# Signs of the weights turned two at a time, their sums on VectorE, the second norm in two parts

### Which function is being tuned?

```python
def _layernorm(x, axis=-1, eps=1e-5):
    m = jnp.mean(x, axis=axis, keepdims=True)
    v = jnp.var(x, axis=axis, keepdims=True)
    return (x - m) / jnp.sqrt(v + eps)

def _L0_attn_ref(x):                  # q = k = v, 16 heads of 64, causal
    qkv = x.reshape(B, S, H, hd).transpose(0, 2, 1, 3)
    q = k = v = qkv
    w = jnp.einsum('bhqd,bhkd->bhqk', q, k) / jnp.sqrt(jnp.asarray(hd, x.dtype))
    w = jnp.where(causal[None, None, :, :], w, mask_value)
    w = jax.nn.softmax(w, axis=-1)
    out = jnp.einsum('bhqk,bhkd->bhqd', w, v)
    return out.transpose(0, 2, 1, 3).reshape(B, S, D)

def _L0_ffn_ref(x, w1, b1, w2, b2):   # w1 is 4096 x 1024, w2 1024 x 4096
    def _binarize(w):
        alpha = jnp.mean(jnp.abs(w), axis=1, keepdims=True)
        return alpha * jnp.sign(w)    # in value
    h = jnp.einsum('bsd,hd->bsh', x, _binarize(w1)) + b1
    h = jax.nn.gelu(h, approximate=False)
    return jnp.einsum('bsh,dh->bsd', h, _binarize(w2)) + b2

x = x + _layernorm(_L0_attn_ref(_layernorm(x)))
x = x + _layernorm(_L0_ffn_ref(_layernorm(x), w1, b1, w2, b2))
```

### Which lines change?

Signs are now written by ScalarE as one-byte numbers, and two neighbouring columns are read as one two-byte word, so that a tile needs four transposes instead of eight and VectorE copies 512 two-byte words without a cast. Each pair of signs stays together, so the columns of a feature chunk are every second element: the rows of w1 and the bias come in another order, the second norm writes its columns in that order (it reads every second element), and the matmuls read the signs with a step of two bytes. All sums of absolute values are on VectorE; ScalarE's 32 absolute-value passes go. `x1` is split: the residual alone (`x1`), then its statistics (`x1s`), and the planner takes statistics and residuals of the attention's result ahead of other tile work; its allowance for VectorE's backlog and its prices are altered.

```diff
-        open_ = [i for i, t in enumerate(tiles) if stage_of[t] < 4][:4]
-        for i in open_:
+        open_ = [i for i, t in enumerate(tiles) if stage_of[t] < 5][:4]
+        for early, i in [(True, i) for i in open_ if tiles[i][0] == "st"] + [(False, i) for i in open_]:
...
+            if early and st > 1:
+                continue
...
-                if at > pe + 0.1 or dve > pe + 0.5 or (w >= 2 and spot(sc_at)):
+                if at > pe + 0.1 or dve > pe + 1.3 or (w >= 2 and spot(sc_at)):
...
                 order.append(("x1", w, n % 4))
-                ready[t] = power(vector(ready[t], 3.1) + 0.1)
+                ready[t] = vector(ready[t], 1.45) + 0.1
                 stage_of[t] = 2
                 return True
...
+                order.append(("x1s", w, n % 4))
+                ready[t] = power(vector(ready[t], 1.75) + 0.1)
+                stage_of[t] = 3
+                return True
...
-                pe += 0.55
+                pe += 0.3
                 uses[b] += 1
-                banks[b] = vector(pe + 0.2, 0.7) + 0.1
+                banks[b] = vector(pe + 0.2, 0.45) + 0.1
...
             if (turned >= i - 3 and LOAD_AT + LOAD * (i + 1) <= pe and act <= pe + GATE
-                    and (i % 2 or dve <= pe + 1.2)):
+                    and dve <= pe + 1.3):
                 order.append(("w1a", i) if i < 32 else ("w2a", (i - 32) // 4, i % 4))
-                act = max(act, pe) + (1.95 if i % 2 else 0.92)
+                act = max(act, pe) + 0.92
+                vector(pe, 1.21)
...
+    w1_rows = w1_in.rearrange("(c i) p d -> c (i p) d", i=2).rearrange("c (q e) d -> c e q d", e=2)
...
-    w1r = sb("w1r", [P, 32, 8, P], SIGN)
-    w2r = sb("w2r", [P, 32, D], SIGN)
+    w1r = sb("w1r", [P, 32, 4, P, 2], SIGN)
+    w2r = sb("w2r", [P, 16, D, 2], SIGN)
+    w1w = w1r.rearrange("p h c r e -> p h (c r e)").bitcast(BF16)
+    w2w = w2r.rearrange("p k d e -> p k (d e)").bitcast(BF16)
...
-    sw = [xn2f[1][:, 2 * i:2 * i + 2, :].rearrange("p a q -> p (a q)") for i in range(4)]
+    sw = [xn2f[1][:, i, :].bitcast(SIGN) for i in range(4)]
+    sww = [xn2f[1][:, i, :] for i in range(4)]
...
-                        mm = pe.matmul(ps_f[b], w1r[:, hc, c, :],
+                        mm = pe.matmul(ps_f[b], w1r[:, hc, c // 2, :, c % 2],
...
-                                       w2r[:, k, 512 * dh:512 * (dh + 1)],
+                                       w2r[:, k // 2, 512 * dh:512 * (dh + 1), k % 2],
...
-                    for a in range(8):
+                    for a in range(4):
                         tr = pe.transpose(ps_fb[b][:, P * a:P * (a + 1)],
-                                          sw[hc % 4][:, P * a:P * (a + 1)], ident)
+                                          sww[hc % 4][:, P * a:P * (a + 1)], ident)
...
-                    if hc % 2:
-                        act.activation(sw[hc % 4], w1raw[hc % 4], AF.Abs,
-                                       accum_out=alpha1[:, hc:hc + 1]).then_inc(s_w1a, 1)
-                        act.wait_ge(s_w1a, hc // 2 + 1)
-                    act.activation(sw[hc % 4], w1raw[hc % 4], AF.Sign).then_inc(s_w1s, 1)
+                    act.activation(sw[hc % 4], w1raw[hc % 4], AF.Sign, saturate=False).then_inc(s_w1s, 1)
                     if 1 <= hc < 29:
                         act.wait_ge(s_w1s, hc)
-                        act.wait_ge(s_w1r, (hc + 1) // 2)
+                        act.wait_ge(s_w1r, hc)
                         load_w1raw(hc + 3)
...
+                elif name == "x1s":
+                    w, t = ev[1:]
+                    n = 4 * w + t
                     dve.wait_ge(s_x1, n + 1)
-                    mean_and_variance(xr[i % NX], mv2[t], ve2[t], s_ve2)
+                    mean_and_variance(xr[TILE[("st", n)] % NX], mv2[t], ve2[t], s_ve2)
...
-                    dve.tensor_scalar(out=xn[:, :, t, 1:P + 1],
-                                      in0=xr[i % NX].rearrange("p (a c) -> p a c", c=P),
+                    dve.tensor_scalar(out=xn[:, :, t, 1:P + 1].rearrange("p (c e) q -> p c e q", e=2),
+                                      in0=xr[i % NX].rearrange("p (c q e) -> p c e q", q=P, e=2),
...
-                    dve.tensor_copy(w1r[:, hc, :, :].rearrange("p c q -> p (c q)"), ps_fb[b], saturate=False
+                    dve.tensor_copy(w1w[:, hc, :], ps_fb[b][:, 0:512]
...
-                elif name == "w1a" and ev[1] % 2 == 0:
+                elif name == "w1a":
...
-                    dve.tensor_copy(w2r[:, 8 * i:8 * i + 8, P * dc:P * (dc + 1)],
-                                    ps_fb[b].rearrange("p (a q) -> p a q", q=P), saturate=False
+                    dve.tensor_copy(w2w[:, 4 * i:4 * i + 4, P * dc:P * (dc + 1)],
+                                    ps_fb[b][:, 0:512].rearrange("p (a q) -> p a q", q=P)
```

More of the change, by code:

```diff
@@ L124, in try_tiles @@
                 if tiles[i - 4] not in steps_done:
+                    if early:
+                        continue
                     break
                 loaded[t] = steps_done[tiles[i - 4]] + (12.0 if pe < 150 else 6.0)
+            if early and st > 1:
+                continue
             if kind == "ln1":
@@ L139, in try_tiles @@
                 ready[t] = power(vector(at, 1.75) + 0.1)
-                stage_of[t] = 1
+                stage_of[t] = 3 if kind == "ln1" else 1
                 return True
-            if st == 1 and kind == "st":
-                if loaded[t] > pe or dve > pe + 0.5 or (w >= 2 and spot(sc_at)):
+            if st == 1:
+                if loaded[t] > pe or dve > pe + 1.3 or (w >= 2 and spot(sc_at)):
                     continue
                 order.append(("x1", w, n % 4))
-                ready[t] = power(vector(ready[t], 3.1) + 0.1)
+                ready[t] = vector(ready[t], 1.45) + 0.1
                 stage_of[t] = 2
                 return True
-            if st in (1, 2):
-                if i >= 8 and (stage_of[tiles[i - 4]] < 4 or xn_free[i % 4] > pe) or dve > pe + 0.5:
+            if st == 2:
+                if dve > pe + 1.3 or (w >= 2 and spot(sc_at)):
+                    continue
+                order.append(("x1s", w, n % 4))
+                ready[t] = power(vector(ready[t], 1.75) + 0.1)
+                stage_of[t] = 3
+                return True
+            if st == 3:
+                if i >= 8 and (stage_of[tiles[i - 4]] < 5 or xn_free[i % 4] > pe) or dve > pe + 1.3:
                     continue
@@ L153, in try_tiles @@
                 ready[t] = vector(ready[t], 0.82) + 0.2
-                stage_of[t] = 3
+                stage_of[t] = 4
                 return True
             b = bank()
-            if banks[b] > pe or (i and stage_of[tiles[i - 1]] < 4):
+            if banks[b] > pe or (i and stage_of[tiles[i - 1]] < 5):
                 continue
@@ L166, in try_tiles @@
             banks[b] = vector(pe + 0.2, 0.7) + 0.1
-            stage_of[t] = 4
+            stage_of[t] = 5
             steps_done[t] = pe + 1.0
@@ L196, in try_prep @@
             if (turned >= i - 3 and LOAD_AT + LOAD * (i + 1) <= pe and act <= pe + GATE
-                    and (i % 2 or dve <= pe + 1.2)):
+                    and dve <= pe + 1.3):
                 order.append(("w1a", i) if i < 32 else ("w2a", (i - 32) // 4, i % 4))
-                act = max(act, pe) + (1.95 if i % 2 else 0.92)
+                act = max(act, pe) + 0.92
+                vector(pe, 1.21)
                 sign_done[i] = act + 0.1
-                if i % 2 == 0:
-                    sign_done[i] = max(sign_done[i], vector(pe, 1.21) + 0.1)
                 signed += 1
@@ L529, in build_program @@
     s_w2r = sem("s_w2r")
-    s_w1a = sem("s_w1a")
-    s_w2a = sem("s_w2a")
     s_al2 = sem("s_al2")
@@ L656, in pe_program @@
                     pe.wait_ge(s_w2s, 4 * dc + i + 1)
-                    for a in range(8):
+                    for a in range(4):
                         tr = pe.transpose(ps_fb[b][:, P * a:P * (a + 1)],
-                                          sw[i][:, P * a:P * (a + 1)], ident)
+                                          sww[i][:, P * a:P * (a + 1)], ident)
                         if a == 0 and u:
@@ L666, in load_w1raw @@
             def load_w1raw(hc):
-                act.dma_start(out=w1raw[hc % 4], in_=w1_in[hc]).then_inc(s_w1d[hc % 4], 16)
+                act.dma_start(out=w1raw[hc % 4], in_=w1_rows[hc // 2, hc % 2]).then_inc(s_w1d[hc % 4], 16)
             def load_w2raw(n):
@@ L692, in act_program @@
                         drained(act, *[("w2t", 7, i) for i in range(4)])
-                        act.wait_ge(s_w2r, 16)
+                        act.wait_ge(s_w2r, 32)
                     drained(act, *[("f1", w, 8 * b + i, 0) for i in range(8)])
@@ L721, in act_program @@
                     act.wait_ge(s_w2d[n % 4], 16 * (n // 4 + 1))
[L722 to L726, removed]
+                    act.activation(sw[q], w2raw[n % 4], AF.Sign, saturate=False).then_inc(s_w2s, 1)
                     if 1 <= n < 29:
```

(18 more changed lines are left out.)

### What did one profiled run look like?

How to read it: one execution, slowest core, us unless ns; L and a number is a source line. 1 busy time by engine, 2 the same in 40 slices (tenths; PEclk the granted TensorE clock), 3 DMA queues, 4 the chain that set the end, 5 groups by cost and what they waited for, 6 DMA issues and landing times.

```text
span 1914.6 us, 38141 instructions; the slowest of 8 cores (1900.8 to 1914.6 us)
## 1 busy us (share of the span) xinstructions
PE 1679.5 (88%) x15872; PEld 812.9 (42%) x15872; DVE 890.9 (47%) x1635; ACT 1324.1 (69%) x1402; POOL 121.1 (6%) x171
## 2 busy tenths in 40 slices
PE   4547789889988998989989999999999999996797
PEld 2334444444444444444444444444444444443343
DVE  7798846643564337333373331733234422124533
ACT  4667854367547865778768987789899899996120
POOL 1010001100110001000010000200001100001000
PEclk8568889999999998999999999999999999998898
DMA  9877662413341335213362142432143411233002
GB/s 266 220 223 231 181 81 57 129 51 87 80 128 45 104 67 133 74 47 105 68 163 59 57 111 68 128 90 65 57 119 96 124 48 52 65 74 80 22 3 42
DMA packets 117465, 186.70 MB, mean 98 GB/s; under 512 B 12592, under 2 KB 92464, under 8 KB 117296
## 3 DMA queue, kind: packets, MB, share of 16 engines
q1 hardware_dynamic: 103472, 133.93, 25.0%
q10 hardware_dynamic: 9216, 33.56, 6.0%
q0 software_dynamic: 4608, 16.78, 5.7%
HBM read 134.81 MB, written 49.42 MB: 96 GB/s over the span
## 4 chain that ended last, share of the span: by engine, by line
PE 64%; ACT 12%; DVE 12%; issue 8%; DMA 2%; POOL 0%; ACTq 0%; SPq 0%; DVEq 0%; POOLq 0%
PE ps_f L636 18%; PE ps_av L583 15%; PE ps_f L622 15%; PE ps_s L558 14%; ACT PT L681 5%; ACT g L696 4%; DVE stat L743 2%; ACT L681 1%; ACT L696 1%; DVE w1r L880 1%; DVE hst L849 1%; DMA w1raw<-w_in 1%; DVE y_win L771 1%; DVE w2r L897 1%; DVE xr L814 1%
## 5 line engine op out<-in xcount | busy, mean ns | idle before, releaser
L681 ACT ACTIVATE PT<-ps_s 128x1024 bf16<-128x1024 f32 (+3 forms) x1152 | 1034.2, 950 | 392.0 <-PE ps_s L558 360.6
L622 PE MATMUL ps_f<-xn2f,w1r 128*128 128x512 bf16 x2048 | 495.1, 386 | 5.8 <-DVE hst L849 2.7
L636 PE MATMUL ps_f<-w2r,g 128*128 128x512 fp8e4 x2048 | 491.1, 381 | 0.0
L583 PE MATMUL ps_av<-vt,PT 128*128 128x65 bf16 x8288 | 376.3, 196 | 77.4 <-DVE y_win L771 44.5
L849 DVE TENSOR_SCALAR hst<-ps_f,stat 128x512 f32<-128x512 f32 x256 | 207.0, 809 | 437.9 <-PE ps_f L622 372.9
L583 PEld LDWEIGHTS ps_av<-vt,PT 128*128 128x128 bf16 x8288 | 296.6, 98 | 255.4 <-issue 214.4
L558 PE MATMUL ps_s<-kq,kt 64*128 64x512 bf16 x1792 | 313.1, 392 | 27.0 <-ACT PT L681 24.0
L622 PEld LDWEIGHTS ps_f<-xn2f,w1r 128*128 128x128 fp8e4 x2048 | 186.1, 99 | 202.1 <-issue 14.0
L636 PEld LDWEIGHTS ps_f<-w2r,g 128*128 128x128 bf16 x2048 | 183.4, 98 | 178.8 <-issue 3.3
L558 PEld LDWEIGHTS ps_s<-kq,kt 64*128 64x128 bf16 x1792 | 75.3, 93 | 258.0 <-issue 135.4
L860 DVE TENSOR_TENSOR o<-ps_f,al2b 128x512 f32<-128x512 f32 x64 | 44.2, 691 | 294.2 <-PE ps_f L636 294.1
(11 more groups left out here) (54 smaller groups left out, 837.8 us busy)
## 6 DMA issues: line engine op xcount, KB each, us to landing
vt<-scr_v SPq DMA_DIRECT2D x280, 130.0 KB, 2.1
xr<-x_in SPq DMA_DIRECT2D x64, 512.0 KB, 5.5
kt<-scr_k SPq DMA_DIRECT2D x224, 128.0 KB, 2.6
w1raw<-w_in ACTq DMA_DIRECT2D x32, 512.0 KB, 6.1
out<-xr SPq DMA_DIRECT2D x32, 512.0 KB, 2.9
w2raw<-w_in ACTq DMA_DIRECT2D x32, 512.0 KB, 6.1
out<-o POOLq DMA_DIRECT2D x32, 512.0 KB, 5.6
scr_v<-xn SPq DMA_DIRECT2D x7, 1040.0 KB, 8.2
```

Of the source, the lines that this page charges most:

```text
L583: mm = pe.matmul(ps_av[:, h, 66 * qb:66 * qb + 65], PT[s % 3][:, h, P * qb:P * (qb + 1)], values[:, 65 * h:65 * h + 65], start=(kc == 0 an ...
L622: mm = pe.matmul(ps_f[b], w1r[:, hc, c, :], xn2f[w % 2][:, c, :], start=(c == 0), stop=(c == 7))
L636: mm = pe.matmul(ps_f[b], g[:, k, P * t:P * (t + 1)], w2r[:, k, 512 * dh:512 * (dh + 1)], start=(k == 0), stop=(k == 31))
L681: exp = act.activation(PT[s % 3][:, :, c0:512], ps_s[s % 2][:, :, c0:512], AF.Exp, bias=-SHIFT, scale=0.125).then_inc(s_exp, 1)
```

### How fast was the old version?

| | |
|---|---|
| time, median of three runs | 1913.72 us (1911.5 to 1913.94) |
| the profiled execution: its own time, its span | 1916.14 us, 1914.6 us |
| spans of the eight cores | 1900.8 to 1914.6 us |
| TensorE matmul busy, share of the span | 1679.5 us, 88% |
| ScalarE busy | 1324.1 us, 69% |
| VectorE busy | 890.9 us, 47% |
| GpSimd busy | 121.1 us, 6% |
| chain of work that ended last | TensorE 64%, ScalarE 12%, VectorE 12%, issue 8%, DMA 2% |

### What did the forecast say?

VectorE was taken to pace the weight preparation, with TensorE nearly always busy behind it. 12 us from VectorE, about 10 from TensorE, 5 at window ends, less 2, made about 25 us: 1889 us, range 1868 to 1908.

### Faster or slower?

Faster: a run takes 1.1% less time than it did.

The changed kernel takes 1892.57 us (median, 1889.23 to 1897.17), the kernel before 1913.83 us in the same comparison: a ratio of 0.9892, 95% interval 0.9867 to 0.9917, so 21 us or 1.1% faster. The forecast was 1889 us.

A forecast was written before the change was run, and what follows sets the result against it.

The forecast's parts named there:

- VectorE sets the pace of the preparation, so 12 us less on it end the preparation sooner: Weight preparation: shorter copies take 51 us off VectorE, added sums put back 39 us; 12 us less moves the rest forward.
- Of TensorE's 27 us of transposes about 10 count: Weight preparation: halved transposes save TensorE about 27 us, slack where VectorE bounds; about 10 us count, late in the stage.
- The split is worth 5 us over all windows: Window ends: splitting the residual lets the next window's first pairs overwrite the old result sooner, some 5 us in all.
- Less some 2 us for the strided read of the second norm: Second norm on the last window: its strided reads cost some 2 us, taken off the gain.
- Transfers may keep the preparation from ending sooner: Weight preparation: transfers, at 215 GB/s from 100 to 150 us, may hold its end, leaving 8 us of the gain.
- The way to the slower side, signs that lie every second byte slow the products: Feed-forward products: byte-strided signs slow 4096 products by 5%, 49 us, to about 1938 us; chance of a slower kernel 0.11.

### Why the prediction came close, and which of its steps failed

The main cause, outright: the kernel is 21 us faster because TensorE has less to do and waits less at the starts of windows, and not because the preparation of the weights ends sooner. The time is that of the slowest core; in the mean of the eight cores the span falls by 25.1 us: TensorE's busy time by 14.2 us (1672.6 to 1658.4), its idle time from 300 to 1000 us by 19.9 us (57.0 to 37.1), while idle time before 300 us grows by 3.4 us and after 1000 us by 5.6 us. The change has two halves. Alone, the weights' half (signs turned as words, all sums on VectorE) measured 1890.1 us, and the new order of tile work (residual and statistics split, residuals first, a larger allowance for VectorE's backlog in the planner) 1892.3 us, so each is worth about 1.15%. Together they give 1.1%, because the preparation is put off.

**"VectorE sets the pace of the preparation, so 12 us less on it end the preparation sooner": right for the weights' half, failed in the whole change.** The prices were right. The copy of 512 words was put at 0.42 us and took 0.417 us; 64 of them in place of casts of 1.218 us, with 32 more sums of 1.21 us, take 12 us from VectorE. But the preparation ends 42 us later. The transposes of w2 on core 1, first and last start, before, with the weights' half alone, and in the changed kernel, in this order (duration min/median/max in ns ahead of them):

```profile
L658 PE MATMUL ps_f<-ident,xn2f x256: 216/219/314, 132.4 to 244.5; 128*128 128x128 bf16 x128
```
```profile
L662 PE MATMUL ps_f<-ident,xn2f x128: 216/219/314, 125.1 to 224.8; 128*128 128x128 bf16 x128
```
```profile
L673 PE MATMUL ps_f<-ident,xn2f x128: 216/219/314, 167.9 to 287.0; 128*128 128x128 bf16 x128
```

So the lighter weights do end the preparation 20 us sooner, and the new order, laid over them, puts it off by 62 us. In the planner tile work is asked before the signs, with the same allowance of 1.3 for VectorE's backlog, and with all sums on VectorE every sign must now wait for that backlog, where before it was every second one. The last of these does not do it by itself, since it holds for the weights' half alone too. When the new order was kept for the time after the last sign, and nothing else altered, the last transpose came at 220.7 us and the kernel took 1878.3 us, 35 us less than before. Which of the new order's parts puts the preparation off most was not separated in the changed kernel. With the weights as before, the larger allowance alone put the last transpose at 250.3 us, the split with residuals first at 252.3 us, and both at 264.2 us, against 244.5 us (core 1).

**What the delay costs.** The changed kernel and the weights' half alone issue the same matmuls, and yet TensorE is busy 1658.4 us against 1646.5 us in the mean of the cores. The same matmuls in more time are slower ones, as those of the first feed-forward product show on core 1, in the changed kernel and with the weights' half alone:

```profile
L637 PE MATMUL ps_f<-xn2f,w1r 128*128 128x512 bf16 x2048 | 495.0, 387 | 4.6 <-DVE hst L858 3.7 <-DVE xn2f L842 0.9
```
```profile
L626 PE MATMUL ps_f<-xn2f,w1r 128*128 128x512 bf16 x2048 | 489.3, 382 | 5.6 <-DVE hst L844 4.0 <-DVE xn2f L828 1.4 <-DVE w2r L892 0.2
```

The 12 us go with the clock. From 200 to 300 us on core 1, the weights' half alone, the changed kernel, and the new order kept for later, in this order (engines PE, PEld, DVE, ACT, POOL; then granted clock, DMA share, GB/s):

```profile
200.00:300.00 100.00, 92.31 (x658) 43.97 (x654) 67.51 (x129) 56.88 (x55) 8.29 (x11) 0.98 0.50 104
```
```profile
200.00:300.00 100.00, 85.19 (x704) 43.04 (x703) 78.01 (x132) 75.79 (x76) 4.90 (x7) 0.89 0.52 149
```
```profile
200.00:300.00 100.00, 94.89 (x657) 45.32 (x656) 67.87 (x126) 54.35 (x51) 6.77 (x11) 1.00 0.33 99
```

With the preparation done by 225 us, TensorE runs through feed-forward pieces at the upper of its two levels, 2.4 GHz (0.98 to 1.00). With the preparation dragging on it pauses, the granted clock averages 0.89, and VectorE is still at 78 of 100 us.

**"Of TensorE's 27 us of transposes about 10 count": too small.** The transposes of both weights fell from 52.9 us (29.7 + 23.2) to 30.5 us (16.9 + 13.6), 22.4 us. With the weights' half alone TensorE's whole busy time falls by 26.1 us and the mean span by 25.3 us, so in sum all of it counts: 7.2 us come back as idle time before 300 us, and 6.5 us of idle time go behind it. With the words alone, the sums left on both engines, the busy time fell by 21.0 us, the mean span by 24.3 us, and the time was 1885.8 us. So it is the halved transposes that pay, and the move of the sums, which takes 32 passes off ScalarE, added nothing that shows. That the words also shorten VectorE's copies was not tried apart from the halved transposes.

**"The split is worth 5 us over all windows": too small.** Waits on TensorE from 300 to 1000 us on core 1, before and in the changed kernel (us in total, times, longest):

```profile
PE ps_av L583 <- DVE y_win L771: 28.6, 11, 6.6
```
```profile
PE ps_av L598 <- DVE y_win L778: 9.5, 7, 2.5
```

TensorE waits there for the division of a head pair's result (`y_win`), which stands in VectorE's queue behind tile work and, at the start of a window, behind the last residual of the old one. The longest wait of the kernel before shows it (core 1; start, length, then the idle time that it ended): residual, its statistics, division, and then TensorE after 6.63 us.

```profile
540.17 1.28 DVE L814 SCALAR_TENSOR_TENSOR xr<-y_win,stat,xr 128x1024 f32<-128x1024 f32 x1
541.55 1.29 DVE L743 BATCH_NORM_STATS2 stat<-xr 128x6 f32<-128x512 f32 x2
543.42 0.69 DVE L771 TENSOR_TENSOR y_win<-ps_av,stat 128x512 f32<-128x512 f32 x1
544.25 0.60 PE L583 MATMUL ps_av<-vt,PT 128*128 128x65 bf16 x8 [6.63 <-DVE y_win L771]
```

Four of the eleven waits have a residual in them, and they make up 20.0 of the 28.6 us. In the changed kernel no wait has one, and the longest is 2.5 us. With the new order alone TensorE's idle time from 300 to 1000 us fell by 19.1 us in the mean. The larger allowance alone took 10.2 us of that (46.8 left, 1897.7 us in time), the split with residuals first 9.2 us (47.8 left, 1892.6 us in time): in that stretch the two add up. In the whole they do not: the split with residuals first also has 9.7 us less idle time before 300 us, which the larger allowance does not keep (5.6 us less with both), and idle time after 1000 us grows by 3 to 6 us in all three.

**"Less some 2 us for the strided read of the second norm": no cost.** The normed rows take 808 ns per tile with a step of two elements, as they did without it.

**"Transfers may keep the preparation from ending sooner", the reason for the cautious end of the sum: right in part, but not what put the preparation off.** In the changed kernel VectorE and ScalarE do wait for weight tiles (16.4 us ahead of the sums of w1 on core 0), and landings of w1 tiles fill the chain from 49 to 90 us. But from 50 to 100 us the transfers run alike on core 1 with the new order kept for later (242 GB/s, against 235 GB/s in the changed kernel); the two part from 100 to 150 us, with 259 GB/s against 211 GB/s and a share of 0.82 against 0.71 of the DMA engines' time. There the transfers had room in the changed kernel. Whether they bound a preparation that ends before 220 us was not tried.

**The way to the slower side, signs that lie every second byte slow the products: did not happen.** The two feed-forward products took 988.6 us together against 986.2 us, and the weight load 100 ns against 99 ns. The Trainium skill, in "TensorE: Matmul & The Clock Gate", section "Weight-path perf modes — Fast Weight Load (FWL) and DoubleRow", lists the fast weight load's read pattern as "packed or strided"; the 100 against 99 ns of the load of w1's signs agree.

The sum was 25 us and the time fell by 21 us. Two terms were too small: the transposes by about 12 us, and the windows by about 8 us (with the new order alone 19.1 us less idle time from 300 to 1000 us and 5.9 us more behind it, 13.2 us where 5 were put). The earlier end of the preparation, put at 12 us, did not come, and its delay cost 12 us of TensorE's clock and 3.4 us of idle time. That the forecast was so near is luck: these errors offset each other.

### What carries over to other kernels?

Look first for work to take from the engine that is busiest over the run, even where another one paces the stage: here the 21 to 26 us of TensorE's work that the weights' half saved came back in full. When a schedule is written by a planner, time each half of a change alone, and look at when the stage that everything else waits for ends, since a new priority can undo what lighter work has won. Here two halves of 1.15% each made 1.1% together, and 1.9% when the new priority was kept out of the preparation.

### What was not expected of the hardware?

A VectorE copy from PSUM has very different prices by the type of its destination: 1218 ns for 1024 elements from bf16 to one-byte numbers, 686 ns for 1024 from bf16 to bf16, 417 ns for 512. The Trainium skill, in "VectorE: DVE Perf Modes", section "What auto-detection actually checks", lets the packed mode 2×_1P engage if every tensor is 16-bit with step ±1; the cast fails that and the word copy meets it, and the prices agree. The other half of the same rule fits the second norm, whose f32 read with a step of two elements cost nothing (808 ns): mode 2×_2P needs one source and the destination in SBUF, with a condition on their outermost dimension, and asks no step of one.

The granted clock shows how far TensorE can pause in the preparation: with the new order kept for later, it was at 0.50, the lower level of 1.2 GHz, throughout the 50 us from 100 us on, in which TensorE was busy 15.44 us (core 1). That seems to have cost little, since VectorE was busy 47.05 us of the same 50, and from 200 us the clock was 1.00. The record of the clock can miss a low stretch: with the words alone it stood at 1.00 on core 2 throughout the first 130 us, and yet the transposes of w1 took 262 to 315 ns there, 311 in the median, as on core 1, whose record has 0.74. At the upper level such a transpose took 216 to 219 ns.
